# A routed two-FFN and attention block: expert weights staged by ScalarE, attention of another form, three indirect DMAs under way

**Trace summary.** The page is one execution under the profiler, slowest core; times in us unless marked ns, Lnnn a source line. Parts: engine busy times, 40 slices in busy tenths (PEclk is TensorE's granted clock), DMA queues, the critical chain, the costliest instruction groups (busy, mean ns, idle before and its releaser), DMA issues.

```text
span 645.1 us, 13528 instructions
## 1 busy us (share of the span) xinstructions
PE 474.0 (73%) x4058; PEld 442.7 (69%) x4058; DVE 319.4 (50%) x1220; ACT 287.3 (45%) x892; POOL 267.0 (41%) x288
## 2 busy tenths in 40 slices
PE   2995396997999910027787988977899996999500
PEld 2995396997999910025675867766799995999500
DVE  2457663663666510014676575676477643555200
ACT  1320063565465600017777757653465562656200
POOL 1156666544444556300000035054555464344564
PEclk9999998999899965558999777877699997999855
DMA  8913464875787301370000001032476765875110
GB/s 237 355 52 130 142 247 139 275 248 160 256 268 246 120 31 37 87 200 2 1 2 2 2 27 45 1 118 60 144 261 217 251 241 173 280 238 208 34 32 25
DMA packets 72933, 90.22 MB, mean 140 GB/s; under 512 B 11261, under 2 KB 49410, under 8 KB 72736
## 3 DMA queue, kind: packets, MB, share of 16 engines
q1 hardware_dynamic: 63504, 71.23, 34.0%
q0 software_dynamic: 8640, 17.52, 8.3%
q10 hardware_dynamic: 720, 0.60, 0.4%
HBM read 23.81 MB, written 19.62 MB: 67 GB/s over the span
## 4 chain that ended last, share of the span: by engine, by line
PE 42%; DMA 20%; ACT 11%; issue 10%; DVE 7%; POOL 5%; SPq 3%; POOLq 0%; ACTq 0%; DVEq 0%
PE bank L977 15%; PE bank L966 14%; DMA sorted_rows<-x_sb,rows 13%; PE bank L932 3%; DMA x<-y_rows,tile_rows 3%; POOL out_x L428 3%; PE bank L1027 2%; PE bank L956 2%; ACT k_by_head L495 2%; PE bank L922 2%; SPq L388 2%; ACT q_by_class L492 2%; ACT probs L502 2%; ACT qkv L476 2%; DMA out_x<-y_rows,tile_rows 2%
## 5 line engine op out<-in xcount | busy, mean ns | idle before, releaser
L457 ACT ACTIVATE hT<-bank,stage_w 128x128 f32<-128x128 f32 x568 | 161.6, 368 | 150.1 <-PE bank L966 147.8
L420 POOL DMA_INDIRECT sorted_rows<-x_sb,rows x128 | 124.0, 969 | 238.9 <-DVE rows L655 164.8
L966 PE MATMUL bank<-xT,stage_w 128*128 128x128 f32 x1136 | 155.2, 281 | 0.5 <-DVE xT L734 0.3
L977 PE MATMUL bank<-w_sb,hT 128*128 x1136 | 153.3, 280 | 0.0
L966 PEld LDWEIGHTS bank<-xT,stage_w 128*128 128x128 f32 x1136 | 143.2, 198 | 1.1 <-issue 1.0
L977 PEld LDWEIGHTS bank<-w_sb,hT 128*128 128x128 f32 x1136 | 141.0, 196 | 1.0 <-issue 0.9
L428 POOL DMA_INDIRECT x<-y_rows,tile_rows x71 | 69.9, 984 | 67.9 <-DMA x<-y_rows,tile_rows 39.4
L428 POOL DMA_INDIRECT out_x<-y_rows,tile_rows x71 | 70.1, 988 | 66.5 <-DMA out_x<-y_rows,tile_rows 30.2
L734 DVE COPY xT<-bank 128x128 f32<-128x128 f32 x142 | 41.1, 290 | 76.9 <-PE bank L956 76.1
L449 ACT ACTIVATE xc_T<-bank 128x512 f32<-128x512 f32 x48 | 28.7, 601 | 100.6 <-PE bank L922 100.6
L922 PE MATMUL bank<-cst,x_sb 128*128 128x128 f32 x192 | 40.9, 353 | 44.4 <-DMA x_sb<-x 44.4
(11 more groups left out here) (94 smaller groups left out, 432.1 us busy)
## 6 DMA issues: line engine op xcount, KB each, us to landing
stage_w<-w_pack SPq DMA_DIRECT2D x142, 322.0 KB
tile_rows<-sorted_rows SPq DMA_DIRECT2D x142, 68.0 KB
x_sb<-x SPq DMA_DIRECT2D x16, 268.0 KB, 5.2
x_sb<-in_x SPq DMA_DIRECT2D x16, 256.0 KB, 5.6
w_pack<-in_w SPq DMA_DIRECT2D x1, 2048.0 KB, 9.6
w_sb<-in_w SPq DMA_DIRECT2D x1, 2048.0 KB, 12.0
sorted_rows<-x_sb,rows POOLq DMA_INDIRECT x128
sorted_rows<-filler SPq DMA_DIRECT2D x17, 68.0 KB, 9.0
```

The lines of the kernel that those rows point to most:

```text
L420: pool.indirect_dma_start(out=sorted_rows, out_offset=bass.IndirectOffsetOnAxis(ap=rows[k][:, t:t + 1], axis=0), in_=x_sb[:, groups[k][0] ...
L457: last = nc.scalar.activation(hT[:, n % HIDDEN, c, :], bank[n % HIDDEN][:, c * P:(c + 1) * P], ACT.Relu, bias=stage_w[:, n % WEIGHT_SLOTS, ...
L966: last = nc.tensor.matmul(bank[n % HIDDEN][:, c * P:(c + 1) * P], stage_w[:, w, c * P:(c + 1) * P], xT[:, n % DEEP, :], start=True, stop=True)
L977: last = nc.tensor.matmul(bank[4 + n % 2][:, 0:D], hT[:, n % HIDDEN, c, :], w2_sb[:, bass.ds(expert[i], 1), c, :], start=(c == 0), stop=(c ...
```

**Old kernel.**

| what | value |
|---|---|
| median of 3 executions | 648.92 us (645.11 to 649.59) |
| the profiled execution | 646.98 us |
| its span in the trace | 645.1 us |
| TensorE matmul busy | 474.0 us (73%), mean granted clock 0.864 |
| VectorE busy | 319.4 us (50%) |
| ScalarE busy | 287.3 us (45%) |
| GpSimd busy | 267.0 us (41%) |
| chain that ended last | PE 42%, DMA 20%, ACT 11%, issue 10%, DVE 7%, POOL 5% |
| stage_w<-w_pack DMAs | 142 of 322.0 KB |
| all DMA | 90.22 MB |

**Computes.**

```python
def ffn(x):                       # x: 8192 x 128
    logits = x @ gate_w.T + gate_b
    top1 = argmax(logits)
    out = 0
    for e in range(8):
        h = relu(x @ w1[e].T + b1[e])
        y = h @ w2[e].T + b2[e]
        out = out + where(top1 == e, y, 0)
    return out

x = x + 0.5 * ffn(layernorm(x))
x = x + attention(layernorm(x))   # softmax(q k / sqrt(8)) v, 64 x 64 for each segment and head, its class of tokens only
x = x + 0.5 * ffn(layernorm(x))
```

**Patch.**

1. The tile's w1 and b1 are copied to the slot by ScalarE, from an address in a register, four tiles ahead, and no longer by SyncE's DMA. VectorE reads b2 straight from the packed weights.
2. GpSimd may have three indirect DMAs under way instead of two, and clears a buffer of 128x256 between each two of them.
3. Attention: q is no longer laid out by class with zeros; a class's scores are matmuls over its own 32 partitions, each class in a PSUM bank of its own. The second gate is computed from two parts: x1 times the gate, as 8 further columns of the qkv matmul, and the attended values, transposed once for each chunk, times the gate by class. That replaces, for each chunk, four transposes, a copy of 128x512 and four small matmuls.
4. The reloaded x is waited for in two steps (3 chunks, then 13) instead of all ahead of the attention's first step, and steps of the routing stand in other places of VectorE's and TensorE's programs.

```diff
-            def stage_weights(f, i, n):
-                expert = load4(sp, ENGINE.SP, expert_of[f], i, E - 1)
...
-                        sp.wait_ge(h_done, freed)
...
-                    sp.dma_start(stage_w[:, w:w + 1, :],
-                                 w_pack[:, bass.ds(expert[j], 1), :]).then_inc(w_staged[w], 16)
...
             for q, item in enumerate(pool_order):
+                if q:
+                    if q >= 2:
+                        pool.wait_ge(paused, q - 1)
+                    nc.gpsimd.memset(pause[:], 0.0).then_inc(paused, 1)
...
-                    if q >= 2:
-                        pool.wait_ge(landed[q % 2], 16 * (q // 2))
+                    if q >= UNDER_WAY:
+                        pool.wait_ge(landed[q % UNDER_WAY], 16 * (q // UNDER_WAY))
...
+                def stage_weights(i):
+
+                    if i % QUAD == 0:
+                        if i in listed:
+                            act.wait_ge(tabled, listed[i] + 1)
+                        for j, value in enumerate(load4(act, ENGINE.Activation, expert_of[f], i, E - 1)):
+                            expert[i + j] = value
+                    n = number(f, i)
+                    if n >= WEIGHT_SLOTS:
+                        act.wait_ge(relu_done, n + 1 - WEIGHT_SLOTS)
+                    nc.scalar.activation(stage_w[:, n % WEIGHT_SLOTS, :], w_pack[:, bass.ds(expert[i], 1), 0:STAGED],
+                                         ACT.Copy).then_inc(w_staged, 1)
+
+                for i in range(STAGES):
+                    stage_weights(i)
                 for i in range(WORK):
                     relu(i)
+                    if i + STAGES < WORK:
+                        stage_weights(i + STAGES)
...
-                if 0 <= j - 2:
-                    copy_chunk("ffn1", j - 2)
                 if 0 <= j + 2 < CHUNKS:
                     act.wait_ge(qkT_done, j + 3)
-                    for r in range(R):
-                        s = slice(r * CLASS_CH, (r + 1) * CLASS_CH)
-                        last = nc.scalar.activation(q_by_class[s, r, :], bank[2][s, 0:P], ACT.Copy)
-                    last.then_inc(q_ready, 1)
+                    nc.scalar.activation(q_T[:], bank[1][:, 0:P], ACT.Copy).then_inc(q_ready, 1)
...
+                if 0 <= j - 1 < CHUNKS:
+                    act.wait_ge(att_T_done, j)
+                    nc.scalar.activation(att_T[:], bank[0][:, 0:P], ACT.Copy).then_inc(att_T_copied, 1)
...
-                            last = nc.tensor.matmul(bank[4 + r // 2][s, (r % 2) * 256:(r % 2) * 256 + 256],
-                                                    q_by_class[:, r, s], k_by_head[:, :, s], start=True, stop=True)
-                        if r % 2:
-                            last.then_inc(scores_done, 1)
+                            last = nc.tensor.matmul(classes[s, r, 0:CLASS_HEADS * SEQ], q_T[rows_r, s],
+                                                    k_by_head[rows_r, :, s], start=True, stop=True)
+                    last.then_inc(scores_done, 1)
...
+            def gate_attended(c):
...
+                nc.tensor.matmul(logits_bank(k)[:, at:at + R * E], att_T[:],
+                                 gate_by_class[:].rearrange("p r e -> p (r e)"), start=True,
+                                 stop=True).then_inc(logits_done, 1)
```

More of the change, by code:

```diff
@@ L170, in sem @@
             return ctx.enter_context(nc.semaphore(name))
-        bank = [ctx.enter_context(nc.psum_tensor(f"bank{i}", [P, 512], F32)) for i in range(8)]
+        bank = [ctx.enter_context(nc.psum_tensor(f"bank{i}", [P, 512], F32)) for i in range(2)]
+        classes = ctx.enter_context(nc.psum_tensor("classes", [P, R, 512], F32))
+        bank += [classes[:, r, :] for r in range(R)]
+        bank += [ctx.enter_context(nc.psum_tensor(f"bank{i}", [P, 512], F32)) for i in range(6, 8)]
         cst = sb("cst", [P, C_END])
@@ L277, in macaron_kernel @@
         routed, tabled = sem("routed"), sem("tabled")
-        landed = [sem(f"landed{s}") for s in range(2)]
+        landed = [sem(f"landed{s}") for s in range(UNDER_WAY)]
         pads_stored = sem("pads_stored")
+        paused = sem("paused")
         rows_loaded = [sem(f"rows_loaded{q}") for q in range(QUADS)]
-        w_staged = [sem(f"w_staged{w}") for w in range(WEIGHT_SLOTS)]
+        w_staged = sem("w_staged")
         x_staged, xT_done, xT_copied = sem("x_staged"), sem("xT_done"), sem("xT_copied")
@@ L304, in ranks_of @@
                 return bank[3][:, 0:n]
-            at = groups[k][1] * R * E
-            return bank[3][:, at:at + n]
+            return bank[4][:, 256:256 + n]
         def wait_landed(eng, q):
-            for m in (q - 1, q):
-                if m >= 0:
-                    eng.wait_ge(landed[m % 2], 16 * (m // 2 + 1))
+            for m in range(max(q - UNDER_WAY + 1, 0), q + 1):
+                eng.wait_ge(landed[m % UNDER_WAY], 16 * (m // UNDER_WAY + 1))
         def load4(eng, which, table, i, top):
@@ L328, in _ @@
             sp.dma_start(w2_sb[:], w2).then_inc(w2_loaded, 16)
+            for r in range(R):
+                for h in range(CLASS_HEADS):
+                    row, channel = r * CLASS_CH + h * HEAD_DIM, (h * R + r) * HEAD_DIM
+                    sp.dma_start(gate_rows[row:row + HEAD_DIM, :],
+                                 gate_w[channel:channel + HEAD_DIM, :]).then_inc(gate_rows_loaded, 16)
             sp.wait_ge(fillers_made, 2)
@@ L376, in _ @@
                         sp.wait_ge(pads_stored, 16 * E * (f + 1))
[L377 to L384, removed]
+                    for quad in quads:
+                        load_rows(f, *quad)
+                    if g == LAST - 1:
+                        store_pads(f)
                 if f == 0:
@@ L543, in centre, with gate_for_attention @@
                 nc.vector.tensor_tensor(gate_c[:], gate_sb[:], bank[4][:, 0:E], ALU.subtract).then_inc(centred, 1)
-                nc.vector.tensor_tensor(wqkv_c[:].rearrange("p r n -> p (r n)"),
-                                        wqkv_sb[:].rearrange("p r n -> p (r n)"), bank[5][:, 0:R * QKV],
+                done(nc.vector.tensor_copy(gate_mean[:], bank[4][:, 0:E]))
+                nc.vector.tensor_tensor(wqkv_c[:, :, 0:QKV], wqkv_sb[:],
+                                        bank[5][:, 0:R * QKV].rearrange("p (r n) -> p r n", r=R),
                                         ALU.subtract).then_inc(centred, 1)
+                dve.wait_ge(centred, 2)
+                nc.vector.tensor_copy(wqkv_c[:, :, QKV:QKVG],
+                                      gate_c[:].unsqueeze(1).to_broadcast([P, R, E])).then_inc(centred, 1)
+            def gate_for_attention():
+                dve.wait_ge(blocks_cleared, 2)
+                dve.wait_ge(gate_rows_loaded, 16 * R * CLASS_HEADS)
+                own()
+                for r in range(R):
+                    s = slice(r * CLASS_CH, (r + 1) * CLASS_CH)
+                    nc.vector.tensor_tensor(gate_by_class[s, r, :], gate_rows[s, :], gate_mean[s, :],
+                                            ALU.subtract).then_inc(gate_ready, 1)
             def moments(use, c):
@@ L729, in stage, with load_experts @@
                                             ALU.subtract, ALU.mult).then_inc(x_staged, 1)
+                listed = {spans[k][0]: list_no[k] for k in spans if k[0] == f}
+                expert = {}
+                def load_experts(i):
+                    if i in listed:
+                        dve.wait_ge(tabled, listed[i] + 1)
+                    for j, value in enumerate(load4(dve, ENGINE.DVE, expert_of[f], i, E - 1)):
+                        expert[i + j] = value
                 def copy_xT(i):
@@ L780, in attention_step @@
             def attention_step(j):
+                if 0 <= j - 1 < CHUNKS:
+                    n = j - 1
+                    dve.wait_ge(ctx_done, n + 1)
+                    if n >= 2:
+                        dve.wait_ge(att_T_done, n - 1)
+                    mine = attended[:, n % 2]
+                    got = bank[6][:, 0:R * ROWS * PAIR].rearrange("p (w d) -> p w d", d=HEAD_DIM + 1)
+                    done(nc.vector.reciprocal(inv_sum[:], got[:, :, HEAD_DIM]))
+                    own()
+                    nc.vector.tensor_tensor(mine, got[:, :, 0:HEAD_DIM],
+                                            inv_sum[:].unsqueeze(2).to_broadcast([P, R * CLASS_HEADS, HEAD_DIM]),
+                                            ALU.mult).then_inc(ctx_used, 1)
+                    dve.wait_ge(ctx_used, n + 1)
+                    chunk = x_sb[:, n * R:(n + 1) * R, :]
+                    theirs = bass.AP(chunk.tensor, chunk.offset,
+                                     [chunk.ap[0], [W + HEAD_DIM, R], [R * HEAD_DIM, CLASS_HEADS], [1, HEAD_DIM]])
+                    nc.vector.tensor_tensor(theirs, theirs, mine.rearrange("p (r h) d -> p r h d", r=R),
+                                            ALU.add).then_inc(x2_ready, 1)
+                    dve.wait_ge(x2_ready, n + 1)
```

(107 more changed lines are left out.)

103 lines of the change are left out of this document (52 added, 51 removed).

**Estimate beforehand.** The prediction took GpSimd's chain of indirect DMAs to bound both FFNs and a loop through ScalarE to bound attention's step. Gains of 18 + 22 + 3 + 16 = 59 us gave 590 us, range 567 to 622 us.

**Outcome.** Change in run time: -17.8%.

The changed kernel takes 531.09 us (median of 10 runs, 527.84 to 533.28) against 645.21 us of the kernel before in the same sessions (10 runs, 641.96 to 649.59). The ratio is 0.8217, with a 95% interval of 0.8185 to 0.8249: 17.8% less. The forecast of 590 us (567 to 622) had the direction right and fell short by half of the gain.

The account below looks back on a forecast made before the run.

Parts of the forecast that it names:

- first FFN, to its last scatter: First FFN: 135 indirect DMAs at 1.6 us from 29 us on end near 250 instead of 268 us, 18 us less.
- second FFN: Second FFN: the 100 or so DMAs after the tiles begin take 160 instead of 185 us, about 22 us less.
- start of the attention: Between first FFN and attention: attention starts earlier, which gives some 3 us.
- steps of the attention: Attention's 8.3 us steps, a loop through ScalarE: 1 us less each, 15 to 18 us in all, summed as 16.
- end of the attention: From the last attention step to the second FFN: the prediction gave no gain here.
- GpSimd's chain as the bound of both FFNs: Both FFNs: GpSimd's indirect DMAs set the end; scatters at 2.03 us against 1.89 us tiles let a backlog grow.
- 1.6 us for each indirect DMA: GpSimd's new period in the FFNs: 1.27 us of before plus an estimated 0.3 us for clearing 256 columns.
- ScalarE's copy just fits into a tile: FFN tiles: ScalarE's work with the new copy and register loads is about 1.75 us of a 1.89 us tile.
- 1 us less for a step of the attention: Attention's step: loses 0.8 us of q copies and a 0.6 us chunk copy, gains two small ones; counted 1 us.
- The clock takes part of it back: Attention: TensorE, less busy, may get a clock below 0.75, eating part of the gain; no size given.
- 3 us at the attention's start and nothing at its end: Attention's two ends: an earlier start gives some 3 us; no gain was counted for the end.
- The way to a slower kernel, 665 us: FFNs: DMAs and tiles at 2.1 us, 142 tiles add 30 us, attention returns 15; slower by over 1%: 0.04.

**Why the prediction had the direction right and half of the size.**

The main cause of the 17.8%: two serial bounds were lifted and the attention's two ends shortened, each by more than was forecast. In the FFNs the bound was GpSimd's chain of indirect DMAs; with the third DMA under way, the clearing and the weights by ScalarE, and the attention as before, the kernel took 575.4 us (ratio 0.8942), 10.6% less. Inside the attention it was the loop of one step through ScalarE and TensorE. The attention's part gave the other 7.3%, about half of it in the steps and half in the ends. Putting only q's old layout and scores back in the changed kernel cost 5.6% of the time of before (564.6 us).

The forecast was a sum of five terms, the last of them nothing. In the profiled executions (645.1 and 526.5 us) they were:

| term | forecast, us less | measured, us less |
|---|---|---|
| first FFN, to its last scatter | 18 | 36.2 |
| second FFN | 22 | 32.1 |
| start of the attention | 3 | 10.8 |
| steps of the attention | 16 | 26.1 |
| end of the attention | 0 | 13.4 |

**GpSimd's chain as the bound of both FFNs: held, but its backlog was misread.** With the third DMA and the clearing alone the kernel took 590.0 us, and 37 scatters instead of 28 left in the same 60 us with the DMA share unchanged at 0.73. With the weights by ScalarE alone it took 604.0 us and 33 left. The prediction read a growing backlog from one scatter in 2.03 us beside one tile in 1.89 us, with 16 matmuls to a tile and so 35.4 tiles. A tile has 17 (a transpose, eight with w1, eight with w2), so the 566 matmuls are 33 tiles, and ScalarE's 128 relu instructions in the same 67 us are 32: the 33 scatters kept pace. The backlog was there already. The first output scatter left at 131.1 us, behind the last of the 64 input scatters, and by then 27 of the 71 tiles had been transposed. At the end the last scatter left 38.6 us after the last tile's matmul in the first FFN and 34.6 us in the second; in the changed kernel 13.1 and 9.8 us. The Trainium skill says in "DMA: Bandwidth & Descriptors", "Issuing engines are not separate DMA queues", that all engines' DMAs run on the same 16 DMA engines and interleave. The two runs agree: taking the weights away quickened GpSimd's scatters, though SyncE had issued the weights.

**1.6 us for each indirect DMA: too much, and with slack on top; this missed 28 us, the largest part.** The prediction added 0.3 us of clearing to the whole 1.27 us of before. The clearing did take 0.33 us, but the gap ahead of a DMA shrank from 0.31 to 0.17 us, and the period was 1.46 us in an undisturbed stretch; the first FFN's 135 scatters went out in 203.3 us, 1.52 us each. That is 11 us less than at 1.6. The forecast put the end of the first FFN at 250 us, 5 us later than 135 times 1.6 from 29 us on, and the first scatter left at 26.7 us and not at 29.2. So it ended at 232 us, and the stretch gained 36 us and not 18. In the second FFN 93 DMAs left in 140 us, 1.51 us each, and it gained 32 us where 22 were forecast (the forecast's own 185 less 160 us would have been 25).

**ScalarE's copy just fits into a tile: held.** The copy takes 0.65 us beside 1.14 us of relu (the prediction read 1.03, by its 35.4 tiles); within the 1.89 us of a tile ScalarE was idle for 0.23 us. What the prediction did not have: with the weights by ScalarE the tiles ran closer together. In the 140 us after the second FFN's first w1 matmul TensorE did 1222 matmuls against 1175, and the first FFN's last one ended at 216.9 us and not at 227.6. With the third DMA alone these stayed near the old (1179 matmuls, 226.0 us).

**1 us less for a step of the attention: too small, since a part of the loop had no number.** The mechanism was named (a loop through ScalarE), but its length was counted as if only ScalarE's saved operations came off, and the matmuls of the scores got no number at all. At the full clock the step went from 8.32 to 5.73 us: 2.6 us. The prediction had 0.8 us for the q copies; the scores' 16 matmul instructions, which went from 1.95 to 0.69 us at full clock, stand on the same loop. With the old copies and scores put back in the changed kernel the full-clock step was 7.90 us, with four copies alone 7.11 and with the wide scores alone 6.94. So q accounts for 2.2 of the 2.6 us, and all else in the step, the removed chunk copy and gate matmuls with it, for 0.4. Over the whole run, four q copies instead of one cost 2.6% (545.1 us) and matmuls over 128 partitions 2.5% (544.7 us): equal parts. The new step is as long as VectorE lets it be: VectorE was busy for 5.5 of the 5.73 us, and the prediction did not name this floor.

**The clock takes part of it back: a lower clock did cost time, its reason is not shown.** The mean interval between two steps fell from 9.26 to 7.52 us only. The granted clock over these intervals was 0.79 and 0.84 before. In the changed kernel an interval at 0.63 took 7.23 us with the same 5.5 us of VectorE's work as the 5.73 us one at the full clock; before, one at 0.84 took 9.69 us and one at full 8.32. So the lower clock cost some 1.4 to 1.5 us in either kernel. The forecast's reason, a TensorE less busy, fits (80% of the time against 85% before), but the kernel with the old attention and only GpSimd's and the weights' parts had 82% and a clock of 0.89. And with TensorE busy for 7.75 us of an 8.3 us step the granted clock was 0.50, which is the 1.2 GHz level. The rest of the mean is VectorE's routing work: at the full clock an interval with some of it took 7.03 us, and the longest interval, 11.34 us, had VectorE busy for 10.45.

**3 us at the attention's start and nothing at its end: both too small.** The time from the last scatter to the first step fell from 21.8 to 11.0 us: before, VectorE waited for the reload of all 16 chunks, now for three. In the kernel with only GpSimd's and the weights' parts the chain of waits there is SyncE issuing the 16 reloads one after the other, from 232.7 to 244.7 us. The prediction gave a number for the earlier start but no row. The end, from the last step to the next FFN's first matmul, fell from 33.2 to 19.8 us, and the prediction did not look at it. Both stayed short with q's old layout (11.0 and 18.8 us) and were long in the kernel with only GpSimd's and the weights' parts (21.9 and 32.7 us). So they belong to the rest of the attention's part. What of it shortened the end was not isolated. Before, the chain of waits has, for each of the last chunks, a transpose, a copy and a gate one after the other:

```profile
450.99 0.97 PE bank L922 x4
451.98 0.60 ACT xc_T L449
452.58 0.14 issue
452.72 1.85 PE bank L932 x8
454.56 0.96 PE bank L922 x4
455.55 0.61 ACT xc_T L449
```

That of the changed kernel has only the small gate matmul there:

```profile
361.68 1.83 PE bank L1166 x32
363.51 0.57 PE classes L1020 x2
```

**The way to a slower kernel, 665 us: did not come.** It needed 2.1 us for an indirect DMA and for a tile; they were 1.5 and 1.89 us in the changed kernel.

**What to carry to other kernels.**

Where one engine's issue chain sets the end, its gain is the number of items times the difference of periods. Count the items on both sides in full (a tile had 17 matmuls here, not 16), and look when a backlog arose before saying that it grows. Take the new period from the instructions in order and don't add a new short instruction in full to a gap that it may fill: 1.6 instead of 1.52 us was 11 us over 135 DMAs here. Where a software pipeline's step is a loop over several engines, cost every instruction on the loop, matmuls too, and then compare it with the busiest engine's own work in one step; what is taken off the loop counts until that floor is reached (5.5 us of VectorE's work in a step of 5.73 us here). Look at a pipeline's two ends by themselves: they gave 24 us of the 118 here.

**What the runs showed of the hardware that was not expected.**

- Narrow matmuls side by side. Sixteen score instructions of 256 columns over 128 partitions, all with 64 output partitions, took 1.95 us at full clock; the same count over 32 partitions, four classes on four different partition groups and PSUM banks, took 0.69 us, 2.8 times as fast, though a single one is recorded with a median of 426 ns. The banks are not the reason: over 128 partitions with the same four banks they took 1.95 us too. The Trainium skill gives up to 4 times for a contraction of at most 32 in "TensorEngine Tiling (Array Packing)", "Theoretical Speedup"; 2.8 is within that.
- A short instruction between two indirect DMAs on GpSimd took part of their gap: 0.31 us without it, 0.17 us ahead of the DMA with it. What fills the gap was not tested, nor was the kernel run with three under way and no clearing.
- A 128x516 copy in SBUF by ScalarE took 0.65 us, and replaced a 322 KB DMA for each tile; the DMA share beside the tiles fell from 0.64 to about 0.25.
